# A two-mixture network on one core: the first mixture's up projection from split single-pass matmuls to fp32 on half the array rows

## The edit

The up projection is no longer done as two fp32r matmuls over 128 array rows on `hi` and `lo`. It is one fp32 matmul per image over 64 array rows: the first image's tokens and weights on partitions 0 to 63, the second's on 64 to 127. So `w1hi`, `w1lo`, `hi` and `lo` are gone with the instructions that made them, the tokens are stored once (`XN2`) and loaded once, with one DMA per tile instead of two each way. In block 3 `xn` has eight buffers instead of four.

In block 4 `body` goes in steps of two experts: ups of k+2 and k+3, then downs of k and k+1. `hp` has three slots, used in the order 0, 1, 2, 0 over the four up steps of two experts; `HPREV` says which GELU must have freed the slot. `hs` has eight slots. The PSUM tensor `wps` is gone: the transposes write to bank 0 of `yp`, wait until the last user of it is weighted, and the downs wait for the copy, which is one ScalarE instruction for both tiles. At the start the transposes come ahead of the first ups.

```diff
-            w1raw = sbuf(ctx, "w1raw", [P, E * H0])
-                        if isinstance(n, int) and n == UNIT - 1:
-                            act.wait_ge(w1_in, 16)
-                            act.activation(w1hi[:], w1raw[:], ACT.Copy).then_inc(w1_hi, 1)
...
-                            pool.tensor_tensor(w1lo[:], w1raw[:], w1hi[:].bitcast(F32), ALU.subtract).then_inc(w1_lo, 1)
...
-                            sp.wait_ge(hi_done, n - 6)
-                            sp.dma_start(split_rows(SD2, n - 7, 0), hi[:, (m - 7) % 4].bitcast(F32))\
...
+                            sp.wait_ge(ln.normed, n - 6)
+                            sp.dma_start(XN2[bass.ds(n - 7, 1)].rearrange("o p w -> (o p) w"), xn[:, (m - 7) % UNIT])\
+                                .then_inc(xn_stored[(m - 7) % UNIT], 16)
...
-                            pool.tensor_tensor(lo[:, b], xn[:, b], hi[:, b].bitcast(F32), ALU.subtract).then_inc(lo_done, 1)
...
-                            act.activation(hi[:, b], xn[:, b], ACT.Copy).then_inc(hi_done, 1)
...
-                        wait(dve, lg_ready, n - 3)
-                        wait(dve, lo_done, n - 3)
-                        ln.dve_scale(dve, n, m, xn[:, m % 4])
+                        wait(dve, lg_ready, n - 7)
+                        wait(dve, xn_stored[m % UNIT], 2 * (n - m % UNIT))
+                        ln.dve_scale(dve, n, m, xn[:, m % UNIT])
...
+            BATCH = 2 * CH0
+            HSLOT, HPREV = (0, 1, 2, 0), (1, 4, 4, 3)
...
-                        for part in range(2):
-                            sp.dma_start(S[C * part:C * part + C, b].bitcast(F32), split_halves(SD2, n, part))\
-                                .then_inc(tok_in[b], 16)
+                        sp.dma_start(S[:, b], XN2[bass.ds(n, 1)].rearrange("o p w -> (o p) w")).then_inc(tok_in[b], 16)
...
-                        wait(pe, gelu_done, SN * (2 * u + b) + s - 1)
+                        wait(pe, gelu_done, SN * (2 * u + b) + s + 1 - HPREV[s % BATCH])
                         for a in range(2):
-                            o = hp[:, s % 2, a, 0:TW]
-                            pe.matmul(o, w1hi[:, s * P:(s + 1) * P], S[:, b, a, :], start=True, stop=False)
-                            mm = pe.matmul(o, w1lo[:, s * P:(s + 1) * P], S[:, b, a, :], start=False, stop=True)
+                            mm = pe.matmul(hp[:, HSLOT[s % BATCH], a, 0:TW], w1[C * a:C * a + C, s * P:(s + 1) * P],
+                                           S[C * a:C * a + C, b, :], start=True, stop=True)
...
-                        for k in range(2 * E):
-                            if k == 1 and move:
+                        for k in range(0, 2 * E, 2):
+                            if k == 2 and move:
                                 transpose(u + 1)
-                            if k + 1 < 2 * E:
-                                ups(u, (k + 1) // E, (k + 1) % E)
-                            elif not last:
-                                ups(u + 1, 0, 0)
-                            downs(u, k // E, k % E)
+                            for j in (k + 2, k + 3):
+                                if j < 2 * E:
+                                    ups(u, j // E, j % E)
+                                elif not last:
+                                    ups(u + 1, 0, j - 2 * E)
+                            if k == 2 and move:
+                                pe.wait_ge(copied, u + 2)
+                            for j in (k, k + 1):
+                                downs(u, j // E, j % E)
+
+                    transpose(0)
                     ups(0, 0, 0)
-                    transpose(0)
+                    ups(0, 0, 1)
+                    pe.wait_ge(copied, 1)
                     every_unit(pe, body)
```

More of the change, by code:

```diff
@@ L249, in build @@
             ln = Norm(ctx, "ln1", 4, 2)
-            w1raw = sbuf(ctx, "w1raw", [P, E * H0])
-            w1_in, w1_hi, w1_lo = (sem(ctx, "p1_" + s) for s in ("w1_in", "w1_hi", "w1_lo"))
+            w1_in = sem(ctx, "p1_w1_in")
             consts, eps_set, x_in, added = (sem(ctx, "p1_" + s) for s in ("consts", "eps", "x", "added"))
@@ L525, in _ @@
                     every_tile(sp, step, UNIT, 7)
-                    for b in range(4):
-                        sp.wait_ge(hi_stored[b], 16 * NT // 4)
-                        sp.wait_ge(lo_stored[b], 16 * NT // 4)
+                    for b in range(UNIT):
+                        sp.wait_ge(xn_stored[b], 16 * NT // UNIT)
                 @block.gpsimd
@@ L543, in step @@
                             pool.tensor_tensor(d, d, zo[:, m // 4, m % 4], ALU.subtract).then_inc(moved, 1)
-                        if exists(n - 5):
-                            b = (m - 5) % 4
-                            pool.wait_ge(hi_done, n - 4)
-                            wait(pool, lo_stored[b], 4 * (n - 5 - b))
-                            pool.tensor_tensor(lo[:, b], xn[:, b], hi[:, b].bitcast(F32), ALU.subtract).then_inc(lo_done, 1)
-                    every_tile(pool, step, UNIT, 5)
+                    every_tile(pool, step, UNIT, 0)
                 @block.tensor
@@ L581, in step @@
                             ln.act_seed(act, n - 2, m - 2, 1)
-                        if exists(n - 4):
-                            b = m % 4
-                            act.wait_ge(ln.normed, n - 3)
-                            wait(act, hi_stored[b], 4 * (n - 4 - b))
-                            act.activation(hi[:, b], xn[:, b], ACT.Copy).then_inc(hi_done, 1)
-                    every_tile(act, step, UNIT, 4)
+                    every_tile(act, step, UNIT, 2)
                 @block.vector
@@ L617, in step @@
                             keep_logits(n - 5, m - 5)
-                    every_tile(dve, step, UNIT, 5)
+                    every_tile(dve, step, UNIT, 5, peeled=2)
         with ExitStack() as ctx:
@@ L784, in body @@
                             act.wait_ge(up_done, 2 * SN * u + k + 1)
-                            wait(act, down_done, 2 * SN * u + k + 1 - 2 * CH0)
-                            act.activation(hs[:, k % (2 * CH0)], hp[:, k % 2, :, 0:TW], ACT.Gelu, bias=b1[:, e, c:c + 1])\
+                            wait(act, down_done, 2 * SN * u + k + 1 - 2 * BATCH)
+                            act.activation(hs[:, k % (2 * BATCH)], hp[:, HSLOT[k % BATCH], :, 0:TW], ACT.Gelu, bias=b1[:, e, c:c + 1])\
                                 .then_inc(gelu_done, 1)
-                            if k == 2 * CH0 + 1 and move:
+                            if k == 2 * BATCH - 1 and move:
                                 copy_weights(u + 1)
-                            if k == CH0 * (SLOT[GAP_STEP] + 3) - 1 and top2:
+                            if k == CH0 * (SLOT[GAP_STEP] + 5) - 1 and top2:
                                 tanh(u + 2)
```

50 lines of the change are left out of this document (20 added, 30 removed).

## The program it belongs to

```
t  = tokens of x (one per pixel, 64 channels)
xf = layer norm of t over the channels
gate = top-2 softmax of (xf @ Wg + bg) over 8 experts, dense weights w
for e in range(8):
    h   = gelu(xf @ W1[e] + b1[e])         # 64 -> 256
    out = out + w[:, e] * (h @ W2[e] + b2[e])   # 256 -> 64
t = t + out
```

## The kernel as it stood

| | |
|---|---|
| profiled execution, own time | 2858.54 us |
| its span | 2856.4 us |
| mean granted TensorE clock | 0.963 |
| PE busy | 2607.2 us (91%) |
| ACT busy | 1577.0 us (55%) |
| DVE busy | 1506.7 us (53%) |
| POOL busy | 509.9 us (18%) |
| first mixture, first up matmul to last down matmul | 468.3 to 2045.8 us |

### Its profile

The page is one execution under the profiler, slowest core; times in us unless marked ns, Lnnn a source line. Parts: engine busy times, 40 slices in busy tenths (PEclk is TensorE's granted clock), DMA queues, the critical chain, the costliest instruction groups (busy, mean ns, idle before and its releaser), DMA issues. The chain is left out here.

```text
span 2856.4 us, 40307 instructions
## 1 busy us (share of the span) xinstructions
PE 2607.2 (91%) x11180; PEld 1431.2 (50%) x11180; DVE 1506.7 (53%) x2823; ACT 1577.0 (55%) x2263; POOL 509.9 (18%) x408
## 2 busy tenths in 40 slices
PE   7966786999999999999999999999799999288897
PEld 2312444555555555555555555555377777133343
DVE  7925885444444444444444444443379998254545
ACT  6712664555555555555555555555456665266665
POOL 4413772000000000000000000000068887000000
PEclk9988998999999999999999999999899999599998
DMA  5476775334342434333343424343122323465552
GB/s 166 148 170 151 201 200 155 85 79 93 70 97 65 98 69 93 79 84 87 76 95 68 97 65 98 73 89 81 25 78 107 114 109 116 125 172 157 149 161 76
DMA packets 159531, 308.44 MB, mean 108 GB/s; under 512 B 38082, under 2 KB 151650, under 8 KB 152162
## 3 DMA queue, kind: packets, MB, share of 16 engines
q1 hardware_dynamic: 157442, 304.39, 41.4%
q10 hardware_dynamic: 2016, 3.21, 0.3%
HBM read 210.12 MB, written 97.39 MB: 108 GB/s over the span
## 5 line engine op out<-in xcount | busy, mean ns | idle before, releaser
L786 ACT ACTIVATE hidden<-hidden_psum,b 128x896 f32<-128x896 f32 x896 | 853.9, 1004 | 705.7 <-PE hidden_psum L735 705.7
L852 DVE SCALAR_TENSOR_TENSOR weighted<-y_psum,b,w_bc 128x448 f32<-128x448 f32 x448 | 306.4, 684 | 922.9 <-PE y_psum L749 909.7
L749 PE MATMUL y_psum<-hidden,w 128*64 128x448 f32 x3584 | 773.3, 552 | 1.4 <-DVE weighted L852 1.4
L734 PE MATMUL hidden_psum<-tokens,w1hi 128*128 128x448 f32 x1792 | 705.9, 394 | 13.9 <-DMA ident<-in_ident 11.1
L735 PE MATMUL hidden_psum<-tokens,w1lo 128*128 128x448 f32 x1792 | 660.4, 369 | 0.0
L734 PEld LDWEIGHTS hidden_psum<-tokens,w1hi 128*128 128x128 f32 x1792 | 336.8, 188 | 332.8 <-ACT hidden L786 294.2
L749 PEld LDWEIGHTS y_psum<-hidden,w 128*64 128x64 f32 x3584 | 217.8, 136 | 349.7 <-issue 244.0
L735 PEld LDWEIGHTS hidden_psum<-tokens,w1lo 128*128 128x128 f32 x1792 | 338.0, 189 | 24.3
L198 ACT ACTIVATE ln_r<-ln_var,eps 128x448 f32<-128x448 f32 x280 | 177.4, 634 | 226.3 <-PE ln_var L183 135.9
L158 PE MATMUL ln_xc<-X,centre 128*128 (+1 forms) x448 | 224.6, 585 | 79.0 <-DVE X L613 56.6
L1048 POOL MEMSET pad_lo<- 128x116 f32 (+1 forms) x4 | 0.8, 265 | 1590.9 <-POOLq L670 1590.9
(11 more groups left out here) (124 smaller groups left out, 2255.2 us busy)
## 6 DMA issues: line engine op xcount, KB each, us to landing
w_bc<-scr_wtok SPq DMA_DIRECT2D x112, 896.0 KB, 10.5
tokens<-scr_split SPq DMA_DIRECT2D x224, 224.0 KB, 3.6
scr_split<-hi SPq DMA_DIRECT2D x112, 224.0 KB, 2.0
scr_split<-lo SPq DMA_DIRECT2D x112, 224.0 KB, 2.0
scr_xn<-xn SPq DMA_DIRECT2D x56, 224.0 KB, 2.0
tokens_plus_y<-scr_xn SPq DMA_DIRECT2D x56, 224.0 KB, 2.7
out<-out_tile SPq DMA_DIRECT2D x56, 224.0 KB, 2.0
X<-in_x SPq DMA_DIRECT2D x6, 1792.0 KB, 7.7
```

The source lines that it names most:

```text
L734: pe.matmul(o, w1hi[:, s * P:(s + 1) * P], S[:, b, a, :], start=True, stop=False)
L749: mm = pe.matmul(yp[C * a:C * a + C, e % 2, 0:TW], w2[:, e, c, :], hs[:, s % (2 * CH0), a, :], start=(c == 0), stop=(c == CH0 - 1))
L786: act.activation(hs[:, k % (2 * CH0)], hp[:, k % 2, :, 0:TW], ACT.Gelu, bias=b1[:, e, c:c + 1])\
L852: dve.scalar_tensor_tensor(out=pr[:, e % 2], in0=yp[:, e % 2, 0:TW], scalar=b2[:, e:e + 1], in1=WB[:, b, e, :], op0=ALU.add, op1=ALU.mult) ...
```

## Forecast, written ahead of the run

TensorE's own stream was taken to bound block 4, VectorE block 3. Terms 145 + 18 + 4 + 3 + 2 = 172 us off 2858.5 give 2686.5, 2684 us for the median; range 2655 to 2775 (forecast's own 2655 to 2720).

## Timing with the edit

Change in run time: -6.0%.

The median of four runs is 2684.76 us (2682.73 to 2689.17), against 2855.44 us in the four runs of the kernel before beside them. The ratio is 0.9404, with a 95% interval from 0.9387 to 0.942. The prediction was 2684 us. The kernel before was measured again beside each later group of runs, with medians from 2855.4 to 2857.6 us, so a difference of two us between groups means nothing.

The account below looks back on a forecast made before the run.

Parts of the forecast that it names:

- Row halves: Block 4 ups: the halves run side by side, one fp32 pass for both images costing 0.373 us; 67 us gained.
- weight loads bound the ups: Block 4 ups: the two images' loads don't overlap, 0.41 us per pass; 2746 us in all; chance 0.17.
- row halves serial: Block 4 ups: halves run one after the other, 0.76 us per pass of both images; about 3373 us; chance 0.13.
- Two experts at a time: Block 4: 0.37 us of array-form changes paid once in two experts, gaining 83 us; new form change taken as equally costly.
- The pair of experts: Block 4: two experts cost 6.34 us against 7.00, 148 us over 224 pairs, taken as 145 for the transposes.
- The step of the ups: Block 4: an expert's eight single-pass matmuls (1.64 us) become four two-pass fp32 ones (1.49 us); 67 us gained.
- block 4 some 1420 us long: Sign of a right forecast: block 4 lasts some 1420 us after the change.
- The third slot: Block 4: three slots suffice; first step's GELU is over at 1.91 us, fourth step begins at 2.24, leaving 0.3 us.
- Block 3: VectorE sets the pace here; its SBUF-only instructions get shorter, gaining 18 us over 56 tiles (bounds nothing to 32).
- long when GpSimd works: Block 3: VectorE's SBUF-only instructions, lines 613 and 212, lengthen while GpSimd works; excess 0.58 us per tile.
- half or more of the excess goes: Block 3: VectorE's excess falls by at least half, 0.33 us for each of 56 tiles, 18 us.
- Block 3's end, block 4's start, block 1: Earlier last store and less VectorE excess, 4 us; earlier `ident` and `WB`, 3 us; no weight split beside line 212, 2 us.

## Afterwards

### Why the prediction was right

**Row halves.** Right: 0.375 us a pass for both images, predicted 0.373. The rival "weight loads bound the ups" failed where it was to fail, in loads that fall in the same 0.19 us; the rival "row halves serial" is what the kernel with both images on the same rows is, and its 3363 us lie by the 3373 worked out for it. The estimate that the prediction made from the Trainium skill ("TensorE: Matmul & The Clock Gate", "Measured speedup vs the span model"), 0.48 us a pass, is not borne out in this long stream.

**Two experts at a time.** Right, and measured alone: 83.0 us in the kernel after and 81 in the kernel before, predicted 83; the new change of form costs 0.355 to 0.371 us, taken as 0.37.

**The pair of experts.** Mis-sized by 8.5 us. The pair was 6.987 us before, not 7.00 (twice a rounded 3.50), which is 2.9 us over 224 pairs; and it is 6.365 us after, not 6.34, since a pass is 0.375 and not 0.373, which is 5.6 us. The step of the ups, 67 us, is where this sits: block 4 has 57.6 us between the kernel with the old ups in the new order and the kernel after. The transposes cost more than they did: the 26 pairs with one take 0.34 us more than the others, where it was 0.18, so 4 us in all where 3 were set aside. The sign "block 4 some 1420 us long" left out the start and the transposes; by the prediction's own 145 it is 1432.5, and it was 1441.5.

**The third slot.** The result held, and so did the margin as the prediction counted it: the first GELU ends at 2.08 us and not 1.91, but the fourth step begins at 1504.44 - 1502.08 = 2.36 and not 2.24. The first pass of a batch is 0.48 us and not 0.373, as the change of form falls in it; that delays both. What the sum left out is the weight load. It has its turn one pass ahead of its matmul, at 1504.06, and it waits for GELU too: it goes at 1504.21 and ends at 1504.40, 0.04 us before the matmul. So the real margin was 0.04 us and not 0.3, and that the slots sufficed was in part luck.

**Block 3.** Size near enough (26.1 and not 18 us), and only half of the mechanism. The step that failed is "long when GpSimd works", with "half or more of the excess goes" as the sum. VectorE's excess depends on how long before GpSimd's end it begins. In the stretch of block 3 the add went from 945 to 781 ns and line 212 from 876 to 764 ns, so 0.28 us a tile, 15 us; the chain of copy and subtraction alone brings 12 of block 3's 26 us back. Neither four buffers nor a second store nor the copy alone brings any back, and GpSimd's instruction alone about 1 us beyond the clock. The rest is open: some 3 us stand beside the granted clock, which from 290 to 400 us was 0.92 before and 1.00 after, and some 11 beside VectorE's waits, of which those for the shifted tile fell from 9.8 us to 1.9 and which the prediction had no term for.

**Block 3's end, block 4's start, block 1.** 3.6, 2.3 and 2.5 us, predicted 4, 3 and 2. At block 1, line 212 beside GpSimd took 1.26 us in place of 3.57, as estimated from the mean and the long one. Its mechanism is the lock again: it ended at 40.95 us in the kernel before, 0.49 behind GpSimd's `w1lo` at 40.46. That the transposes ahead of the ups would bring `WB` earlier stood in the prediction; the first two pairs of experts together took 7.3 us more than ordinary ones before and take 4.2 more now.

**What made it exact.** That the total came within 1 us is luck. The terms missed by 9 us too much in block 4 and 8 too little in block 3, which cancel. The 5.5 us behind block 4 belong to no term and need no cause: over the traces of all kernels with the same code there, that part takes 804.9 to 810.6 us, and the traces of before and after lie at opposite ends. The profiled execution after is also the fastest of its four, 2 us below the median. By its terms the forecast was good to some 10 us.

### What to carry to other kernels

Where the contraction has half the array's rows, put another half's work beside it, and count it by passes: two fp32 passes of both halves (0.75 us) beat the two split single-pass matmuls for each of two images (0.82 us), though a half alone costs as much as a full one. Group work by array form, 0.35 to 0.37 us for each round trip here, and give the engine that frees the banks one more of them than the group seems to need. Count the margin to the weight load, which goes a pass ahead of its matmul. A wait that stands a step or two too early can cost more than its length, when TensorE's clock falls behind it: 22.6 us here, 7 of them waiting. Before adding up a trace section by section, look how much a section with the same code differs between traces, 5 us here.

### What was not expected of the hardware

- VectorE and GpSimd block each other by whole instructions: 178 of 178 overlapping VectorE instructions that read two SBUF operands end 0.47 to 0.50 us after GpSimd's. What it costs depends on the moment: one more GpSimd instruction a tile, which kept it busy 92% of the time, made a tile of block 3 2.88 us long in place of 2.86, and the same number of instructions behind ScalarE's copy 3.11.
- An idle stretch of TensorE of 2.9 us ahead of each of seven pairs of images was followed, each time within a microsecond, by a granted clock of 0.50 and matmuls of almost twice the length; one of 0.70 and one of 1.86 us with matmuls between them left it at 1.00.
- A weight load that goes ahead of its matmul is held by the wait for the matmul's PSUM bank: 78.6 us of such waits for GELU in the ups, with 2.7 us at the matmuls.
